# Last attention's first pass: reordering the parts of the second chunk, the sigmoid, the splits and the entries

## The chip, the cores and the metric

The kernel runs as one program on the 8 cores of one Trainium2 chip. Cores 2c and 2c+1 hold image c of the batch; each computes the whole of the shared stages and its own half of the query rows. The cores never talk to each other. The metric is the device time of one execution in microseconds (us), which is that of the slowest core.

## The reference

Four layers run one after the other on an input of 4 x 64 x 64 x 128: an attention whose softmax runs over queries, a channel attention with cosine energies, a neighbourhood-attention block with its MLP, and a gated residual block with causal attention. The change is inside the last one, whose reference is:

```python
c1 = conv_same(jax.nn.elu(x), W1, b1)
c2 = conv_same(c1, W2, b2)
a, b = jnp.split(c2, 2, axis=-1)
c3 = a * jax.nn.sigmoid(b)
f = c3.reshape(B, N, C)
q = f @ Wq + bq
k = f @ Wk + bk
v = f @ Wv + bv
dot = jnp.einsum('bnd,bmd->bnm', q, k) / scale
mask = jnp.tril(jnp.ones((N, N), jnp.float32), -1)
dot = dot - (1.0 - mask) * 10000000000.0
dot = dot - jnp.max(dot, axis=-1, keepdims=True)
e = jnp.exp(dot) * mask
probs = e / (jnp.sum(e, axis=-1, keepdims=True) + 1e-10)
atten = jnp.einsum('bnm,bmd->bnd', probs, v)
```

N is 4096 and C is 128; q and k have 4 columns, v has 16.

## The kernel before

The last layer (`gated_conv_attention`) keeps the image in 8 chunks of 8 image rows (512 pixels). It has three stretches. First the ELU and the first convolution run chunk by chunk. Then comes the stretch that the change edits, here called the first pass: the second convolution, the gate, the projections to q, k and v, and the row maxima of the scores. Last comes the second pass, which makes the scores again, exponentiates them and multiplies them with the values.

In the first pass the second convolution is done in five blocks, `BLOCKS = [(0, 2), (2, 2), (4, 2), (6, 1), (7, 1)]` (first chunk, count), called b0 to b4. Vertically it is a short-convolution scheme: each block has four sums of rows (planes), and each plane gives one "point" for the gate half and one for the value half. GpSimd makes a plane (L2038), ScalarE rounds it to its high half (`split_plane`, L2300), GpSimd subtracts for the low half (L2043), and TensorE multiplies: a point is 9 matmuls (L79 to L81), 512 columns wide in blocks of two chunks and 256 wide in blocks of one. The points run in the order 1, 2, 0, 3 (`ORDER`), first those of the gate, then those of the value half ("a"). ScalarE copies point 1 out (`take_middle`, L2310); VectorE combines it with point 2 (`begin_sums`, L2491 and L2492), adds point 0 (`end_even`, L2499) and takes off point 3 (`end_odd`, L2506). ScalarE takes the sigmoid of the gate (L2358), VectorE multiplies the halves (`multiply`, L2516), and c3 of the block's chunks is there. `select_own` (L2461, L2465) then picks the core's own query rows of a chunk.

The chunks of block b are projected during block b+1 (`projected_in`): in b1 chunks 0 and 1, in b2 chunks 2 and 3, in b3 chunks 4 and 5, in b4 chunk 6, and chunk 7 after the blocks. A projection is two matmuls on TensorE, k and q (`project`, L2136), two copies with bias on ScalarE (`copy_projected`, L2319), and a split in three bfloat16 parts: ScalarE rounds k and q to parts (L2331), VectorE subtracts them (`subtract_parts` step 0, L2454), ScalarE rounds the rest, VectorE subtracts again (step 1), and ScalarE writes the last rounding into q_stack and k_stack (`stack`, L2334, L2335). Single buffers `qk` and `part` serve all chunks, so a chunk's copies wait for the stack of the one before. The values are a projection of their own (`project_values`, L2142; `split_values`, L2470 to L2476 on VectorE).

The row maxima are a list of entries `FIRST`: entry i is one score tile of 128 queries by up to 512 keys, one matmul on TensorE (`first`, L2160, plus a mask matmul on the diagonal, L2163) and one reduction on VectorE (`maximum`, L2425). There are 72 of them, 2(g+1) for chunk g, numbered by chunk: chunk 0 has 0 and 1, chunk 1 has 2 to 5, chunk 2 has 6 to 11, chunk 3 has 12 to 19, chunk 4 has 20 to 29, chunk 5 has 30 to 41, chunk 6 has 42 to 55, chunk 7 the rest. Entry i needs the stack of its chunk, and one of three score banks: it waits until VectorE has reduced entry i-3. Two further entries turn the finished maxima round and split them (L2434 to L2443).

Every engine works through its instructions in the order in which the Python loops write them. The orders on TensorE, ScalarE and VectorE are written out by hand, and semaphore counts tie them together. `ENTRIES` says, for each block, how many entries are issued during the gate points, during points 2 and 0 of the value half, and after point 3; `share(entries, k, n)` is the k-th of n parts. The work banks rotate over three (`begin`: use u waits until the owner of use u-3 has copied it out).

Of the kernel before, what the change touches and what calls it, by code (L numbers as in the profile page):

```python
# [18 lines left out]
HW = 64  # L19
# [1675 lines left out]
POINTS = 4  # L1695
# [68 lines left out]
def gated_conv_attention(nc, x, work_tok, y, early, ahead):  # L1764
# [22 lines left out]
    with ExitStack() as ctx:  # L1787
# [107 lines left out]
        ENTRIES = ((0, 0, 0), (0, 2, 2), (2, 6, 4), (4, 6, 3), (6, 6, 3))  # L1895
# [6 lines left out]
        left_first = ahead_of[placed:]  # L1902
        PLANES_AT = {2: [(0, 0), (0, 1)], 3: [(0, 2), (0, 3)], 5: [(1, 0), (1, 1)], 6: [(1, 2), (1, 3)]}
# [176 lines left out]
        def _(pe):  # L2080
# [99 lines left out]
            for b in range(len(BLOCKS)):  # L2180
                to_project = projected_in(b)
                for n, k in enumerate(ORDER):
                    point("gate", b, k, share(gate_first[b], n, POINTS - 1) if n < POINTS - 1 else [])
                    if n == 2:
                        for g in to_project[:1]:
                            project(g)
# [10 lines left out]
            for i in share(left_first, 0, 2):  # L2197
# [4 lines left out]
            for i in share(left_first, 1, 2):  # L2202
# [77 lines left out]
        def _(act):  # L2280
# [39 lines left out]

            def stack(g):
                before = 2 * len(STACKS) * g
                for step in range(2):
                    for k, name in enumerate(STACKS):
                        n = "qk".index(name)
                        if step == 0:
                            copied(act, (name, g))
                        else:

                            act.wait_ge(rest_ready, before + k + 1)  # L2330
                        act.activation(part[:, n, 0:WIDTH[name]], qk[:, n, 0:WIDTH[name]], ACT.Copy).then_inc(part_ready, 1)  # L2331

                act.wait_ge(rest_ready, before + 2 * len(STACKS))
                act.activation(q_stack[:, g * WIDTH["q"]:(g + 1) * WIDTH["q"]], qk[:, 0, 0:WIDTH["q"]], ACT.Copy)  # L2334
                act.activation(k_stack[:, g * CHUNK:(g + 1) * CHUNK], qk[:, 1, :], ACT.Copy).then_inc(stacked, 1)  # L2335

# [10 lines left out]
            for b in range(len(BLOCKS)):  # L2347
                to_project = projected_in(b)
                take_middle("gate", b)
                for g in to_project[:1]:  # L2350
                    copy_projected(g)
                    stack(g)
                if 2 <= b + 1 < len(BLOCKS):
                    split_plane(b + 1, 0)
                    split_plane(b + 1, 1)
                copied(act, ("gate", b, 3))
                rows = gate[:, :, 0:pairs_of(b) * HW]
                act.activation(rows, rows, ACT.Sigmoid).then_inc(gate_ready, 1)  # L2358
                take_middle("a", b)
                for g in to_project[1:]:  # L2360
                    copy_projected(g)
# [395 lines left out]
```

## Time and profile before

| | |
|---|---|
| time, median of 3 runs | 970.2 us (968.88 to 972.22) |
| the profiled execution | 968.7 us, of which the span of the slowest core (core 4) is 966.8 us |
| spans of the 8 cores | 961.3 to 966.8 us |
| TensorE / VectorE / ScalarE / GpSimd busy over the span | 89% / 69% / 51% / 35% |
| mean granted TensorE clock, core 4 | 0.951 of 2.4 GHz |

The span runs from a core's first to its last instruction; the 1.9 us beside it lie around it. The first pass of the last layer lies between 741 and 891 us of the span of core 4, the second pass between 891 us and the end. All rows are of core 4, with times in us from the start of its span.

### The profile page before, as it was taken

The page shows a single profiled execution, that of the slowest core. Times are in us where ns is not written, and L with a number is a line of the kernel's source. Part 1 is how long each engine was busy: PE and PEld are TensorE (multiplying, and loading weights), DVE is VectorE, ACT ScalarE, POOL GpSimd, SP SyncE. Part 2 cuts the span into 40 slices and gives each one's busy share as a digit, 9 for nine tenths or more (in the row PEclk, how much of TensorE's full clock was granted, in tenths as well). Part 3 has the DMA queues.
Part 4 walks back from the last instruction along what each step waited for, and adds up shares of the span by engine and source line. Part 5 has one row for each costly group of instructions (what it writes and reads, how often), then busy time and mean ns, then how long its engine had stood idle before and what let it go on. Part 6 is the DMA issues. An engine that isn't in the chain of part 4 may idle for free. (4 is left out here: it accounts for less than half of the span.)

```text
span 966.8 us, 13691 instructions; the slowest of 8 cores (961.3 to 966.8 us)
## 1 busy us (share of the span) xinstructions
PE 862.1 (89%) x4862; PEld 591.7 (61%) x4862; DVE 666.5 (69%) x1326; ACT 494.6 (51%) x831; POOL 337.9 (35%) x313
## 2 busy tenths in 40 slices
PE   6879999999999799999877897499799987777997
PEld 3545555555555678888655786399677765552553
DVE  2568989898986865455796775674652466778775
ACT  3468888788884622223253775353132333413775
POOL 0056666666765001100037873040668032100000
PEclk9789999999999999999998999799899999986999
DMA  5000000000000100000255451400000000000000
GB/s 117 1 1 1 1 0 1 1 1 0 1 1 0 31 0 1 1 1 1 44 134 157 145 156 53 123 2 1 1 1 0 1 1 1 0 1 0 12 12 22
DMA packets 39250, 24.80 MB, mean 26 GB/s; under 512 B 2832, under 2 KB 38288, under 8 KB 39184
## 3 DMA queue, kind: packets, MB, share of 16 engines
q1 hardware_dynamic: 38640, 23.68, 9.2%
q8 instruction: 39, 0.64, 0.3%
q10 hardware_dynamic: 544, 0.26, 0.1%
q14 instruction: 27, 0.22, 0.1%
HBM read 18.68 MB, written 8.91 MB: 29 GB/s over the span
## 5 line engine op out<-in xcount | busy, mean ns | idle before, releaser
L394 POOL TENSOR_TENSOR l_exps_low<-l_exps,l_exps_high 128x512 fp32r<-128x512 f32 x128 | 161.2, 1287 | 74.7 <-ACT l_exps_high L343 74.6
L411 DVE TENSOR_SCALAR_CACHE_REDUCE l_exps<-l_score 128x1024 f32<-128x1024 f32 x128 | 151.4, 1219 | 7.1 <-PE l_score L204 7.0
L331 ACT ACTIVATE l_exps<-l_exps,l_neg_max 128x4096 f32<-128x4096 f32 x32 | 119.0, 3718 | 3.0 <-DVE l_neg_max L416 0.3
L343 ACT ACTIVATE l_exps_high<-l_exps 128x512 fp32r<-128x512 f32 x128 | 75.6, 623 | 53.1 <-PE l_work L227 36.2
L227 PE MATMUL l_value<-l_exps,l_h_scaled 128*128 128x512 f32 x150 | 76.5, 591 | 0.0
L436 DVE TENSOR_TENSOR l_x_ch<-l_x_ch,l_value 128x512 f32<-128x512 f32 x70 | 48.0, 686 | 17.0 <-PE l_value L227 15.8
L79 PE MATMUL l_value<-l_exps_high,l_tok_low 128*128 128x512 f32 x128 | 53.8, 421 | 3.7 <-DVE l_exps_low L868 2.6
L727 ACT ACTIVATE l_plain<-l_energy 128x512 f32<-128x512 f32 x40 | 23.9, 599 | 62.1 <-PE l_energy L616 26.5
L2378 ACT ACTIVATE l_exps<-l_score 128x512 f32<-128x512 f32 (+3 forms) x80 | 40.9, 542 | 28.7 <-PE l_score L2229 21.1
L227 PE MATMUL l_work<-l_exps,l_h_scaled 128*128 128x512 f32 x106 | 55.0, 601 | 0.2 <-ACT l_h_scaled L352 0.2
L79 PE MATMUL l_work<-l_ahead_plane_high,l_ahead_w_low 128*128 128x512 f32 (+1 forms) x120 | 51.7, 430 | 3.7 <-ACT l_exps L2310 3.7
L204 PE MATMUL l_score<-l_g_stack,l_f_stack 64*128 64x512 f32 x256 | 49.4, 457 | 4.4 <-issue 2.7
L2160 PE MATMUL l_score<-l_k_stack,l_q_stack 128*128 128x512 bf16 (+1 forms) x72 | 32.2, 464 | 22.6 <-DVE l_maxima L2425 16.6
L204 PEld LDWEIGHTS l_score<-l_g_stack,l_f_stack 64*128 64x128 f32 x256 | 19.9, 187 | 51.2 <-issue 47.4
L79 PE MATMUL l_value<-l_exps_high,l_h_low 128*128 128x512 f32 x75 | 50.2, 670 | 0.0
L81 PE MATMUL l_value<-l_exps_high,l_tok_high 128*128 128x512 f32 x128 | 50.2, 392 | 0.0
L80 PE MATMUL l_value<-l_exps_low,l_tok_high 128*128 128x512 f32 x128 | 50.0, 391 | 0.0
L2425 DVE TENSOR_REDUCE l_maxima<-l_score 128x1 f32<-128x512 f32 (+1 forms) x72 | 43.0, 651 | 5.2 <-PE l_score L2160 4.6
L80 PE MATMUL l_work<-l_ahead_plane_low,l_ahead_w_high 128*128 128x512 f32 (+1 forms) x120 | 43.3, 361 | 0.0
L81 PE MATMUL l_work<-l_ahead_plane_high,l_ahead_w_high 128*128 128x512 f32 (+1 forms) x120 | 43.3, 361 | 0.0
L1308 ACT ACTIVATE l2a_turned<-l2a_turn 98x512 f32<-98x512 f32 x64 | 33.7, 606 | 18.1 <-PE l2a_turn L1216 17.9
L594 POOL MEMSET l_l2a_dense<- 128x1568 f32 x6 | 8.5, 1411 | 90.5 <-PE l_energy L81 78.8
(312 smaller groups left out, 2197.9 us busy)
## 6 DMA issues: line engine op xcount, KB each, us to landing
l2a_v_tile<-l_v_regions SPq DMA_DIRECT2D x32, 196.0 KB
l_v_regions<-l_v SPq DMA_DIRECT2D x16, 168.0 KB
l_y<-whole_tok_b SPq DMA_DIRECT2D x8, 256.0 KB, 3.5
whole_tok_a<-l_y SPq DMA_DIRECT2D x4, 512.0 KB, 6.1
l_v<-l2a_n_tok SPq DMA_DIRECT2D x8, 256.0 KB
l2b_w_stage<-in_l_w SPq DMA_DIRECT2D x1, 1152.0 KB, 9.0
whole_tok_a<-in_x SPq DMA_DIRECT2D x2, 512.0 KB, 8.1
out<-whole_tok_b SPq DMA_DIRECT2D x4, 256.0 KB, 2.3
```

What stands on the lines that cost most here:

```text
L79: pe.matmul(out, left[1], right[0], start=start, stop=False)
L80: pe.matmul(out, left[0], right[1], start=False, stop=False)
L81: return pe.matmul(out, left[0], right[0], start=False, stop=stop)
L204: mm = pe.matmul(score_ps[i % 2][:, half * CHUNK:(half + 1) * CHUNK], f_stack[rows, t * P:(t + 1) * P], g_stack[rows, a:a + CHUNK], start= ...
L227: pe.matmul(out, h_scaled[:, pair % H_RING, :], exps[:, (GROUP * pair + 1) % RING, c * CHUNK:(c + 1) * CHUNK], start=False, stop=last).the ...
L331: act.activation(exps[:, slot, :], exps[:, slot, :], ACT.Exp, bias=neg_max[:, slot:slot + 1], accum_out=total[:, slot:slot + 1]).then_inc( ...
L343: act.activation(exps_high[:, i % HALVES, :], exps[:, t % RING, c * CHUNK:(c + 1) * CHUNK], ACT.Copy).then_inc(exps_high_ready, 1)
L394: pool.tensor_tensor(exps_low[:, i % HALVES, :], exps[:, t % RING, c * CHUNK:(c + 1) * CHUNK], exps_high[:, i % HALVES, :].bitcast(F32), A ...
L411: dve.tensor_scalar(exps[:, slot, q * QUARTER:(q + 1) * QUARTER], score_ps[i % 2][:, :], 1.0, None, ALU.mult, ALU.max, accum_out=quarter_m ...
L436: dve.tensor_tensor(out, out, sum_bank(pair, c), ALU.add).then_inc(value_added, 1)
L2378: act.activation(full_exps(i), score_ps[i % 3][:, skip:CHUNK], ACT.Exp, scale=SCALE4).then_inc(exp_ready, 1)
L2425: dve.tensor_reduce(maxima[:, t, c:c + 1], ps[:, 0:wide], AX.X, ALU.max).then_inc(first_used, 1)
```

## The change

Nothing is computed that was not computed before; instructions change places on three engines.

- Entries: `ENTRIES` changes. The shares issued with the gate points go from points 1, 2 and 0 to points 2, 0 and 3 ("a point later"); VectorE reduces the first share before `end_even` and the other two after it, ahead of `subtract_parts` of the block's first chunk and of `end_odd`. b1 issues 5 entries in place of 4, b2 11 for 12, b3 11 for 13, b4 15 as before; 14 in place of 12 are left after the blocks.
- Parts of the second chunk (b1 to b3): VectorE does `subtract_parts` step 0 ahead of `begin_sums("a")` and step 1 right behind it. Before, step 0 came after the first share of value entries and the split of the values, and step 1 after `end_even("a")`.
- ScalarE: `stack` is cut in `make_parts` and `stack`. Between the two roundings of a chunk there now stand one split of the next block's planes, or the sigmoid (`open_gate`) where the block projects two chunks. The sigmoid so moves from ahead of `take_middle("a")` to behind it in b1 to b3. In b4 it stays where it was.
- After the blocks: TensorE issues 2 of the left entries ahead of the projection of chunk 7 (before: 6 of 12), the other 12 behind it. VectorE reduces 5 ahead of the first subtraction, 3 between the two, and 6 behind the second one, ahead of `split_values`.

The diff:

```diff
-        ENTRIES = ((0, 0, 0), (0, 2, 2), (2, 6, 4), (4, 6, 3), (6, 6, 3))
+        ENTRIES = ((0, 0, 0), (0, 2, 3), (1, 6, 4), (4, 3, 4), (6, 6, 3))
...
+        LEFT_AHEAD, LEFT_AT = 2, (5, 8)
...
-                    point("gate", b, k, share(gate_first[b], n, POINTS - 1) if n < POINTS - 1 else [])
+                    point("gate", b, k, share(gate_first[b], n - 1, POINTS - 1) if n > 0 else [])
...
-            for i in share(left_first, 0, 2):
+            for i in left_first[:LEFT_AHEAD]:
                 first(i)
             for g in chunks_of(last_block):
                 project(g)
                 project_values(g)
-            for i in share(left_first, 1, 2):
+            for i in left_first[LEFT_AHEAD:]:
                 first(i)
...
+            def make_parts(g, step):
+                before = 2 * len(STACKS) * g
+                for k, name in enumerate(STACKS):
+                    n = "qk".index(name)
+                    if step == 0:
+                        copied(act, (name, g))
+                    else:
+                        act.wait_ge(rest_ready, before + k + 1)
+                    act.activation(part[:, n, 0:WIDTH[name]], qk[:, n, 0:WIDTH[name]], ACT.Copy).then_inc(part_ready, 1)
...
+            def open_gate(b):
+                copied(act, ("gate", b, 3))
+                rows = gate[:, :, 0:pairs_of(b) * HW]
+                act.activation(rows, rows, ACT.Sigmoid).then_inc(gate_ready, 1)
...
                 take_middle("gate", b)
                 for g in to_project[:1]:
                     copy_projected(g)
+                    make_parts(g, 0)
+                    split_next()
+                    make_parts(g, 1)
+                    split_next()
                     stack(g)
-                if 2 <= b + 1 < len(BLOCKS):
-                    split_plane(b + 1, 0)
-                    split_plane(b + 1, 1)
-                copied(act, ("gate", b, 3))
-                rows = gate[:, :, 0:pairs_of(b) * HW]
-                act.activation(rows, rows, ACT.Sigmoid).then_inc(gate_ready, 1)
+                if len(to_project) < 2:
+                    open_gate(b)
                 take_middle("a", b)
                 for g in to_project[1:]:
                     copy_projected(g)
+                    make_parts(g, 0)
+                    open_gate(b)
+                    make_parts(g, 1)
+                    split_next()
                     stack(g)
-                if 2 <= b + 1 < len(BLOCKS):
-                    split_plane(b + 1, 2)
-                    split_plane(b + 1, 3)
+                    split_next()
...
-                for n in range(2):
+                for i in share(gate_first[b], 0, POINTS - 1):
+                    maximum(i)
+                end_even("gate", b)
+                for n in (1, 2):
                     for i in share(gate_first[b], n, POINTS - 1):
                         maximum(i)
-                end_even("gate", b)
-                for i in share(gate_first[b], 2, POINTS - 1):
-                    maximum(i)
                 for g in to_project[:1]:
                     subtract_parts(g, 0)
                 end_odd("gate", b)
                 for g in to_project[:1]:
                     subtract_parts(g, 1)
                     split_values(g)
+                for g in to_project[1:]:
+                    subtract_parts(g, 0)
                 begin_sums("a", b)
+                for g in to_project[1:]:
+                    subtract_parts(g, 1)
                 for i in share(value_first[b], 0, 2):
                     maximum(i)
                 for g in to_project[1:]:
                     split_values(g)
-                    subtract_parts(g, 0)
                 for i in share(value_first[b], 1, 2):
                     maximum(i)
                 end_even("a", b)
-                for g in to_project[1:]:
-                    subtract_parts(g, 1)
...
-            for i in share(left_first, 0, 2):
+            for i in left_first[:LEFT_AT[0]]:
                 maximum(i)
             for g in chunks_of(last_block):
                 subtract_parts(g, 0)
+                for i in left_first[LEFT_AT[0]:LEFT_AT[1]]:
+                    maximum(i)
                 subtract_parts(g, 1)
+                for i in left_first[LEFT_AT[1]:]:
+                    maximum(i)
                 split_values(g)
```

## Rows read from the trace of the kernel before

**Rows 1.** Windows by stretch, core 4: us, busy per engine (instructions), granted clock, DMA.
```profile
758.50:784.70 26.20, 22.88 (x104) 16.81 (x103) 15.07 (x30) 11.69 (x23) 5.42 (x5) 1.00 0.00 1
784.70:815.96 31.26, 26.23 (x115) 17.79 (x113) 20.31 (x40) 10.84 (x23) 9.56 (x12) 0.96 0.00 1
815.96:839.91 23.95, 19.01 (x113) 15.57 (x112) 17.00 (x38) 8.42 (x19) 2.71 (x4) 0.91 0.00 1
839.91:861.80 21.89, 16.97 (x105) 13.79 (x103) 17.26 (x36) 6.63 (x15) 1.33 (x2) 0.92 0.00 1
861.80:875.50 13.70, 7.49 (x23) 3.62 (x22) 9.95 (x22) 3.45 (x8) 0.00 (x0) 0.73 0.01 1
```

**Rows 2.** Waits between 758 and 892 us: total us, times, longest us.
```profile
DVE l_exps L2491 <- PE l_work L81: 17.0, 4, 5.4
ACT l_part L2331 <- DVE l_qk L2454: 17.5, 8, 5.4
DVE l_qk L2454 <- ACT l_part L2331: 9.7, 6, 2.9
```

**Rows 3.** Timeline of ScalarE in b1: start, us, [idle before <-releaser].
```profile
772.44 1.04 ACT L2358 ACTIVATE l_exps<-l_exps 128x1024 f32<-128x1024 f32 x1
773.39 0.67 ACT L2310 ACTIVATE l_exps<-l_work,l_ahead_cols 128x512 f32<-128x512 f32 x1
773.96 1.04 ACT L2319 ACTIVATE l_qk<-l_work,l_ahead_cols 128x512 f32<-128x512 f32 x2
...
779.49 0.94 ACT L2331 ACTIVATE l_part<-l_qk 128x512 bf16<-128x512 f32 x2 [3.67 <-DVE l_qk L2454]
```

**Rows 4.** Timeline of TensorE in b1 to b4 and after.
```profile
774.11 0.50 PE L79 MATMUL l_work<-l_ahead_plane_high,l_ahead_w_low 128*128 128x512 f32 x1 [1.24 <-ACT l_exps L2310]
...
783.63 0.38 PE L2160 MATMUL l_score<-l_k_stack,l_q_stack 128*128 128x512 bf16 x1 [2.08 <-ACT l_k_stack L2335]
...
791.79 1.02 PE L2136 MATMUL l_work<-whole_tok_a,l_ahead_w_k 128*128 128x512 f32 x2
...
795.23 1.05 PE L2142 MATMUL l_work<-l_ahead_w_v,whole_tok_a 128*128 128x128 f32 x8
...
812.55 0.38 PE L2160 MATMUL l_score<-l_k_stack,l_q_stack 128*128 128x512 bf16 x1 [4.00 <-ACT l_k_stack L2335]
...
868.29 1.91 PE L2136 MATMUL l_work<-whole_tok_a,l_ahead_w_k 128*128 128x512 f32 x2
```

**Rows 5.** Timeline of VectorE; each L2461 shown follows the multiply of b1, b2, b3, b4.
```profile
787.55 0.72 DVE L2461 TENSOR_SCALAR whole_tok_a<-whole_tok_a,l_ahead_own 128x256 f32<-128x256 f32 x1
...
794.63 1.15 DVE L2454 SCALAR_TENSOR_TENSOR l_qk<-l_part,l_ahead_cols,l_qk 128x512 f32<-128x512 bf16 x2 [1.39 <-ACT l_part L2331]
...
803.50 0.69 DVE L2491 TENSOR_TENSOR l_exps<-l_exps,l_work 128x512 f32<-128x512 f32 x1 [5.44 <-PE l_work L81]
...
806.85 1.14 DVE L2454 SCALAR_TENSOR_TENSOR l_qk<-l_part,l_ahead_cols,l_qk 128x512 f32<-128x512 bf16 x2
...
818.97 0.35 DVE L2461 TENSOR_SCALAR whole_tok_a<-whole_tok_a,l_ahead_own 128x256 f32<-128x256 f32 x1
...
844.21 0.35 DVE L2461 TENSOR_SCALAR whole_tok_a<-whole_tok_a,l_ahead_own 128x256 f32<-128x256 f32 x1
...
865.05 0.35 DVE L2461 TENSOR_SCALAR whole_tok_a<-whole_tok_a,l_ahead_own 128x256 f32<-128x256 f32 x1
...
872.23 1.15 DVE L2454 SCALAR_TENSOR_TENSOR l_qk<-l_part,l_ahead_cols,l_qk 128x512 f32<-128x512 bf16 x2 [2.88 <-ACT l_part L2331]
873.79 1.15 DVE L2454 SCALAR_TENSOR_TENSOR l_qk<-l_part,l_ahead_cols,l_qk 128x512 f32<-128x512 bf16 x2 [0.41 <-ACT l_part L2331]
...
881.94 8.19 DVE L2425 TENSOR_REDUCE l_maxima<-l_score 128x1 f32<-128x512 f32 x14
```

**Rows 6.** Windows of 4 us around the longest wait of TensorE.
```profile
812.00:816.00 4.00, 3.45 (x12) 2.06 (x12) 1.46 (x3) 1.02 (x3) 2.70 (x4) 0.68 0.00 0
```

**Rows 7.** Timeline of GpSimd at the end of b1.
```profile
786.38 1.73 POOL L2038 TENSOR_TENSOR l_exps<-l_image 128x256 f32<-128x256 f32 x1
```

More of the change, by code:

```diff
@@ L2319, in copy_projected @@
                     act.activation(qk[:, n, 0:WIDTH[name]], bank_of((name, g))[:, 0:WIDTH[name]], ACT.Identity, bias=col[:, 3 + n:4 + n]).then_inc(act_copied, 1)
-            def stack(g):
[L2322 to L2333, printed above, removed]
+            def make_parts(g, step):
[7 more added lines that the diff above has]
+                    act.activation(part[:, n, 0:WIDTH[name]], qk[:, n, 0:WIDTH[name]], ACT.Copy).then_inc(part_ready, 1)
+            def stack(g):
+                act.wait_ge(rest_ready, 2 * len(STACKS) * (g + 1))
                 act.activation(q_stack[:, g * WIDTH["q"]:(g + 1) * WIDTH["q"]], qk[:, 0, 0:WIDTH["q"]], ACT.Copy)
                 act.activation(k_stack[:, g * CHUNK:(g + 1) * CHUNK], qk[:, 1, :], ACT.Copy).then_inc(stacked, 1)
+            def open_gate(b):
+                copied(act, ("gate", b, 3))
+                rows = gate[:, :, 0:pairs_of(b) * HW]
+                act.activation(rows, rows, ACT.Sigmoid).then_inc(gate_ready, 1)
             for g in range(3):
@@ L2348, in _, with split_next @@
                 to_project = projected_in(b)
+                splits = iter(range(POINTS) if 2 <= b + 1 < len(BLOCKS) else ())
+                def split_next():
+                    for n in splits:
+                        split_plane(b + 1, n)
+                        return
                 take_middle("gate", b)
@@ L2361, in _ @@
                     copy_projected(g)
+                    make_parts(g, 0)
+                    open_gate(b)
+                    make_parts(g, 1)
+                    split_next()
                     stack(g)
-                if 2 <= b + 1 < len(BLOCKS):
-                    split_plane(b + 1, 2)
-                    split_plane(b + 1, 3)
+                    split_next()
             for g in chunks_of(last_block):
                 copy_projected(g)
+                make_parts(g, 0)
+                make_parts(g, 1)
                 stack(g)
@@ L2564, in _ @@
                 subtract_parts(g, 0)
+                for i in left_first[LEFT_AT[0]:LEFT_AT[1]]:
+                    maximum(i)
                 subtract_parts(g, 1)
+                for i in left_first[LEFT_AT[1]:]:
+                    maximum(i)
                 split_values(g)
-                if g == chunks_of(last_block)[0]:
-                    for i in share(left_first, 1, 2):
-                        maximum(i)
             for g in chunks_of(last_block):
```

## The prediction

> **What bounds the kernel now.** I read the windows by stretch first, cut at the starts of the blocks on TensorE [rows 1]. From b1 to the projection of chunk 7 no engine is full. The five stretches last 117.0 us; VectorE works 79.6 of them (15.07 + 20.31 + 17.00 + 17.26 + 9.95) and TensorE 92.6. VectorE thus stands still for 37.4 us and TensorE for 24.4. From then on VectorE alone sets the end: its last 14 reductions follow each other without a gap, 8.19 / 14 = 0.585 us each [rows 5], and the second pass starts behind them. So the question is not work but waiting: how much earlier does VectorE finish the same reductions? The table of waits says what is waited for [rows 2]: VectorE waits 17.0 us for the second value point (`begin_sums`), ScalarE 17.5 us for a subtraction before it can round the second parts, VectorE 9.7 us for the parts; TensorE waits 2.08 and 4.00 us for a stack [rows 4]. The timelines show this as one loop per block: project, copy, round, subtract, round, subtract, stack, entries. The second chunk's loop is the slow one, because its two subtractions stand far back in VectorE's order.
>
> **How I count.** Along the new orders I walk each block, with the durations of the rows and a few hundredths of a microsecond from engine to engine. The milestone is the end of a block's multiply, where the first L2461 behind it starts: before at 787.55, 818.97, 844.21 and 865.05 [rows 5]. A reduction issued more or less by then counts 0.6 us.
>
> **b1.** Nothing differs up to the stack of chunk 0. Then ScalarE did two splits, the sigmoid (0.95 us) and only then `take_middle`, at 773.39 [rows 3], so TensorE began its second value point at 774.11 after waiting 1.24 us [rows 4]. With the sigmoid behind, `take_middle` ends at about 772.3 and the point starts at 772.5, when the projection of chunk 1 is over: 1.6 us. The copies of chunk 1 then start at 772.5 in place of 773.96 [rows 3]. Copies and first rounding take 1.8 us (1.04 and 0.94, the rounding by the row of the second one, less the overlap [rows 3]); VectorE, whose next instruction is now this subtraction, does it at 774.3 to 775.4, `begin_sums` to 776.5, and step 1 to 777.6. Before, ScalarE got to its second rounding only at 779.49, after waiting 3.67 us [rows 3]. The stack is there at 778.6, ahead of entry 2, which waited 2.08 us until 783.63 [rows 4]. The block ends on TensorE near 781.1 and its multiply at 783.9: 3.65 us earlier, with one reduction more done: **4.25 us**.
>
> **b2.** The edit of the entries costs here. Entry 5 now stands behind the third matmul group of gate point 3, and VectorE must reduce it before the first subtraction of chunk 2. The point ends 3.44 us after the projection begins (791.79 to 795.23 [rows 4]); its matmuls and the reduction add 1.1, so the subtraction starts 4.5 us after the projection, where it started 2.84 us after it (794.63 [rows 4, 5]). Queued behind it are `end_odd`, step 1, chunk 2's stack and, on ScalarE, `take_middle`. The stack is 1.5 us later, but the two splits and the sigmoid (about 1.5 us together) no longer stand between it and `take_middle`: the second point, and `begin_sums` at 11.7 us after the projection (803.50 - 791.79 [rows 4, 5]), come out where they were. So the first half gains nothing, and with the projection at 787.6 `begin_sums` is at 799.3. In the second half the subtraction that stood 3.35 us behind `begin_sums` (806.85 [rows 5]) falls into VectorE's wait of 5.44 us ahead of it, at 798.0; step 1 follows at 800.5, and chunk 3's stack is there at 802.6 instead of 812.5. The wait of 4.00 us at 812.55 [rows 4] goes. In its place TensorE waits about 1.4 us for the reduction of entry 6, which step 1 now holds back: 2.6 us net. Behind the old wait the granted clock fell to 0.68 over 4 us [rows 6], at its lower level of 1.2 GHz for part of them; some 3.4 us of work there is about 2.0 at 2.4 GHz: 1.4 us. The multiply ends at 810.7, 8.3 us earlier: **4.0 us** from this block.
>
> **b3.** The points are half as wide, so the loop weighs more and VectorE is nearly full. The third share holds the first subtraction again, by about 1.9 us, and is paid by splits and sigmoid as in b2. VectorE's wait ahead of `begin_sums` (about 5 us, one of the four of [rows 2]) shrinks to about 2, since one entry instead of three lies in the second point and step 0 of chunk 5 is done in the wait; smaller waits give 0.7. Multiply ends at 831.0, 13.2 us earlier, with two reductions fewer: 12.0 in all, **3.7 us** here.
>
> **b4.** Only chunk 6 is projected. Entries 29 to 32 fill the time in which VectorE waited about 2 us for the first parts, one of six such waits that sum to 9.7 us [rows 2]. The wait for `take_middle` behind the sigmoid stays, since b4 keeps that order. Multiply ends at 849.0, 16.05 earlier less 1.2 us: 14.85, **2.85 us** here.
>
> **The last projection.** It was issued 3.2 us after c3 was there, behind six entries (865.05 to 868.29 [rows 4, 5]); now it goes at once, and VectorE's 2.88 us in front of 872.23 is filled by reductions. But entry 44 now stands behind projection and values on TensorE, and these run at the lower clock (1.91 us for k where 1.02 was enough [rows 4]): it lands some 4.2 us after the start, while VectorE has `select_own` and two reductions (2.1 us) to do. It waits 2.1 us where it waited 2.88 and 0.41 [rows 5]: **1.15 us**. With TensorE at 2.4 GHz there, 1.7 us more would be saved, the lower bound.
>
> **What could not be read off.** Splits now come earlier, and GpSimd's plane work runs under other VectorE instructions. The trace shows the price: a `select_own` step took 0.72 us while GpSimd worked and 0.35 us alone [rows 5, 7]. In b1 GpSimd now works under the two subtractions of chunk 0, of 1.07 us each. None of it to a doubling is 0 to 2.1 us; `take_middle` has 0.2 us of slack, so 0 to 1.9. On the other side the select of b1 gets free of GpSimd (0.6). I take 0.5 us of loss, near the half overlap. The moved ScalarE splits (0.3 to 0.5 us each) lie in waits for a subtraction, which were up to 3.67 us [rows 3]; without that cover they would cost their own length, as they did before.
>
> **Sum.** 4.25 + 4.0 + 3.7 + 2.85 + 1.15 - 0.5 = 15.5 us. The profiled execution, 968.7 us, would become 953.2. It lies 1.5 us below the median of 970.2, so I forecast **954.7 us**. This leaves 37.4 - 16 = 21 us of VectorE's waiting, and TensorE's 24.4 us of idle time is more than is taken from it.
>
> **Rivals.** (a) The second chunk's parts come later than I walk, by 1.5 us in each of b1 to b3; VectorE then stands at step 0 and `begin_sums`, the bank and point 3 behind it are late by as much: 4.5, and another 1 for the held first subtraction, 960. For it: VectorE waits 1.39 and 2.88 us for parts already [rows 5]. Against: ScalarE is busy 11.69 of 26.20 us in b1 and less later [rows 1]. 0.14.
> (b) GpSimd's work doubles the subtractions wherever they meet: 2 us more than I took, 956.7. For it: the doubled step [rows 5]. Against: later planes are half as wide. 0.08. The Trainium skill (Perfetto Trace Analysis, Optimizing Scalar/DVE Operations) says that GpSimd and VectorE share an SBUF read port, so that work put on both at once may not help. By that rule the earlier splits give back part of what they win, and this case's rows agree in the one place where both are seen.
> (c) Slower: TensorE falls to 1.2 GHz and stays there through b3 and b4, because one long wait is replaced by many short ones. Its work there is 36.0 us at a mean clock of 0.915 [rows 1], 32.9 at full and 65.8 at half, against 45.8 us that the two stretches last: 20 us lost, 8.3 won in b1 and b2, about 982. It begins to cost once the mean is below 0.84 (32.9 / 39.3), and the kernel is slower than before from 0.61 down. For it: the clock did fall behind the 4 us wait [rows 6]. Against: in b1, with waits of 1.24 and 2.08 us, it stayed at 1.00 [rows 1]. 0.04. The Trainium skill (TensorE: Matmul & The Clock Gate, A second HAM failure mode: psum-queue depth-cycling) tells of a kernel whose TensorE idled briefly between groups and whose clock swung between its levels; b1 here speaks against that.
> (d) The moves do nothing together: the stack comes earlier, but VectorE's wait only moves to the held subtraction. About 970. 0.04.
>
> **Numbers.** Forecast (951 to 958) 0.70, (a) 0.14, (b) 0.08, (c) 0.04, (d) 0.04. Range: from 954.7 less 1.7 for the clock, 0.5 for no loss to GpSimd and 2 for a walk that is too careful, 950.5, to just above (a), 962. What a measurement of this kernel can tell from no change is about 0.3%, 2.9 us: faster 0.92, same 0.04, slower 0.04.
>
> **What would show it.** In the changed profile: multiply ends near 784, 811, 831 and 849; entries behind point 3 of b1 and b2 no longer wait for a stack; ScalarE's wait for a subtraction ahead of the second rounding falls from 5.4 us to under 1 in b2 and b3; the first subtraction of chunk 2 starts 4.5 us after its projection; 14 reductions of 0.585 us start near 866 and the second pass keeps its length. I am wrong if `begin_sums` of b2 is later than 800, if VectorE waits over 3 us at step 0, or if the clock of b3 and b4 is under 0.84.

## The result, and the profile after

The changed kernel takes 958.82 us (median of 20 runs) where the kernel before takes 969.94: a ratio of 0.9887, 95% interval 0.9877 to 0.9897, by which it is 11.0 us less. Forecast were 15.5 us less and 954.7 us.

In some executions of any kernel here one die runs for a while at a lower clock, which cores 4 to 7 did not do in any profile used below. So beside times I compare the length of the first pass on these four cores: from the end of b0's multiply to the end of the copy that turns the last maxima (L2434 before, L2452 after). It does not depend on when a core reaches the pass. The median of these four cores falls from 129.9 to 118.8 us: 11.1, all of the gain in time. All eight cores lay between 127.3 and 131.3 before and lie between 118.6 and 119.0 now.

The stretches of core 4 after the change, cut at the same places as [rows 1] (columns as there):

```profile
756.35:781.20 24.85, 23.87 (x108) 17.51 (x108) 19.83 (x32) 11.58 (x23) 9.61 (x8) 1.00 0.00 1
781.20:807.83 26.63, 24.26 (x108) 16.43 (x108) 19.89 (x37) 10.72 (x23) 6.03 (x9) 1.00 0.00 0
807.83:830.15 22.32, 17.52 (x109) 13.43 (x110) 18.82 (x39) 10.08 (x23) 4.58 (x6) 1.00 0.00 1
830.15:850.86 20.71, 17.25 (x103) 14.23 (x104) 17.30 (x36) 5.10 (x11) 0.00 (x0) 0.92 0.00 1
850.86:861.04 10.18, 5.94 (x22) 2.47 (x22) 9.02 (x19) 2.81 (x6) 0.00 (x0) 0.92 0.00 0
```

They last 104.7 us in place of 117.0. VectorE stands still for 19.8 us (37.4 before): 17.6 less. But its busy time has risen from 79.6 to 84.9 us, although these stretches hold three of its instructions fewer (163 for 166). That is the first thing the forecast did not have. In b1 and b2 TensorE is now busy 23.87 of 24.85 and 24.26 of 26.63 us.

The timeline of VectorE on core 4. The L2479 answer to the L2461 of [rows 5], L2472 to L2454, L2443 to L2425:

```profile
766.64 0.68 DVE L2524 TENSOR_TENSOR l_exps<-l_exps,l_work 128x512 f32<-128x512 f32 x1
767.24 2.52 DVE L2472 SCALAR_TENSOR_TENSOR l_qk<-l_part,l_ahead_cols,l_qk 128x512 f32<-128x512 bf16 x2
769.69 0.21 DVE L2488 TENSOR_TENSOR l_v_row<-l_work,l_ahead_v_bias 128x64 f32<-128x64 f32 x1
769.93 0.93 DVE L2491 CAST l_v_ext<-l_v_row 128x64 fp32r<-128x64 f32 x1
770.89 1.23 DVE L2494 TENSOR_TENSOR l_v_ext<-l_v_row,l_v_ext 128x64 fp32r<-128x64 f32 x1
...
772.91 1.15 DVE L2472 SCALAR_TENSOR_TENSOR l_qk<-l_part,l_ahead_cols,l_qk 128x512 f32<-128x512 bf16 x2 [0.79 <-ACT l_part L2331]
...
775.17 2.08 DVE L2472 SCALAR_TENSOR_TENSOR l_qk<-l_part,l_ahead_cols,l_qk 128x512 f32<-128x512 bf16 x2
...
783.39 0.35 DVE L2479 TENSOR_SCALAR whole_tok_a<-whole_tok_a,l_ahead_own 128x256 f32<-128x256 f32 x1
...
790.88 0.69 DVE L2443 TENSOR_REDUCE l_maxima<-l_score 128x1 f32<-128x512 f32 x1 [2.94 <-PE l_score L2164]
791.49 1.14 DVE L2472 SCALAR_TENSOR_TENSOR l_qk<-l_part,l_ahead_cols,l_qk 128x512 f32<-128x512 bf16 x2
...
793.14 1.57 DVE L2472 SCALAR_TENSOR_TENSOR l_qk<-l_part,l_ahead_cols,l_qk 128x512 f32<-128x512 bf16 x2
...
797.86 1.15 DVE L2472 SCALAR_TENSOR_TENSOR l_qk<-l_part,l_ahead_cols,l_qk 128x512 f32<-128x512 bf16 x2 [2.25 <-ACT l_part L2331]
...
811.18 0.35 DVE L2479 TENSOR_SCALAR whole_tok_a<-whole_tok_a,l_ahead_own 128x256 f32<-128x256 f32 x1
...
833.11 0.35 DVE L2479 TENSOR_SCALAR whole_tok_a<-whole_tok_a,l_ahead_own 128x256 f32<-128x256 f32 x1
...
852.64 0.35 DVE L2479 TENSOR_SCALAR whole_tok_a<-whole_tok_a,l_ahead_own 128x256 f32<-128x256 f32 x1
...
868.12 8.19 DVE L2443 TENSOR_REDUCE l_maxima<-l_score 128x1 f32<-128x512 f32 x14
```

What GpSimd did at that time, in b1:

```profile
766.34 1.44 POOL L2044 TENSOR_TENSOR l_ahead_plane_low<-whole_tok_b,l_ahead_plane_high 128x512 fp32r<-128x512 f32 x1 [21.42 <-ACT l_ahead_plane_high L2301]
767.74 1.74 POOL L2039 TENSOR_TENSOR whole_tok_b<-l_image 128x512 f32<-128x512 f32 x1
769.45 1.36 POOL L2044 TENSOR_TENSOR l_ahead_plane_low<-l_exps,l_ahead_plane_high 128x512 fp32r<-128x512 f32 x1
770.77 1.27 POOL L2039 TENSOR_TENSOR whole_tok_b<-l_image 128x512 f32<-128x512 f32 x1
...
775.44 1.53 POOL L2044 TENSOR_TENSOR l_ahead_plane_low<-whole_tok_b,l_ahead_plane_high 128x512 fp32r<-128x512 f32 x1 [3.41 <-ACT l_ahead_plane_high L2301]
```

A pair of subtractions takes 1.15 us when GpSimd is idle and 2.52 and 2.08 us when its plane work runs; a 128x64 cast takes 0.93 us in place of 0.20, and the 128x64 subtraction behind it 1.23 in place of 0.22. `end_odd` (L2524), one of whose operands lies in PSUM, stays at 0.68 with GpSimd at work. The wait of 2.94 us in front of the reduction of entry 5 is the hold that the edit of the entries brings.

The waits, in the columns of [rows 2] (758 to 893 us):

```profile
ACT l_part L2331 <- DVE l_qk L2472: 8.7, 4, 2.8
DVE l_qk L2472 <- ACT l_part L2331: 6.8, 4, 2.2
DVE l_maxima L2443 <- PE l_score L2164: 2.9, 1, 2.9
```

ScalarE waits 8.7 us for subtractions where it waited 17.5; what is left stands in the first chunk of b2, b3 and b4 and in chunk 7, and at a second chunk it no longer waits. On TensorE the waits for stacks of 2.08 and 4.00 us [rows 4] have become 0.28 and none, and the forecast wait for entry 6 is there:

```profile
771.36 0.50 PE L79 MATMUL l_work<-l_ahead_plane_high,l_ahead_w_low 128*128 128x512 f32 x1 [0.63 <-ACT l_exps L2311]
778.37 0.38 PE L2161 MATMUL l_score<-l_k_stack,l_q_stack 128*128 128x512 bf16 x1 [0.28 <-ACT l_k_stack L2337]
...
802.47 0.39 PE L2161 MATMUL l_score<-l_k_stack,l_q_stack 128*128 128x512 bf16 x1 [1.44 <-DVE l_maxima L2443]
```

### The profile page after: what moved, and what is told of

The parts are those of the page before. It is cut to its first block and busy times, and to the rows that moved or that the text cites. A ratio compares the mean times of both kernels' runs of the same rounds, so it can differ in the third digit from the quotient of the medians.

```text
span 959.8 us, 13691 instructions; the slowest of 8 cores (950.5 to 959.8 us)
## 1 busy us (share of the span) xinstructions
PE 860.5 (90%) x4862; PEld 589.2 (61%) x4862; DVE 672.5 (70%) x1326; ACT 495.0 (52%) x831; POOL 338.9 (35%) x313
## 5 line engine op out<-in xcount | busy, mean ns | idle before, releaser
L727 ACT ACTIVATE l_plain<-l_energy 128x512 f32<-128x512 f32 x40 | 23.9, 599 | 62.1 <-PE l_energy L616 26.5
L204 PEld LDWEIGHTS l_score<-l_g_stack,l_f_stack 64*128 64x128 f32 x256 | 19.8, 186 | 51.3 <-issue 47.4
L2443 DVE TENSOR_REDUCE l_maxima<-l_score 128x1 f32<-128x512 f32 (+1 forms) x72 | 43.4, 652 | 6.1 <-PE l_score L2161 3.1
L1308 ACT ACTIVATE l2a_turned<-l2a_turn 98x512 f32<-98x512 f32 x64 | 34.0, 606 | 19.1 <-PE l2a_turn L1216 19.0
```

The costliest lines, as they stand in the source:

```text
L204: mm = pe.matmul(score_ps[i % 2][:, half * CHUNK:(half + 1) * CHUNK], f_stack[rows, t * P:(t + 1) * P], g_stack[rows, a:a + CHUNK], start= ...
L2443: dve.tensor_reduce(maxima[:, t, c:c + 1], ps[:, 0:wide], AX.X, ALU.max).then_inc(first_used, 1)
```

## The experiments

The table gives the ends of the multiplies of b1 to b4 and of the pass, in us after the end of b0's multiply, as medians of cores 4 to 7. In the runs of the changed kernel and its variants each core lies within 0.2 us of the median at the end of b3, except where the parts are undone (81.2 to 83.3) and where the splits come early in b1 to b3 (74.9 to 76.2).

Behind b3 the level of TensorE's clock differs between the cores of one execution. In the changed kernel b4 takes 19.5 us on cores 4 and 6, at a granted clock of 0.91, and 18.6 on cores 5 and 7, at 0.99 and 1.00. The rest of the pass takes 24.8 us on cores 4 and 6, whose last k projection takes 1.10 us (the higher level), and 26.0 to 26.1 on cores 5 and 7, where it takes 2.05 (the lower one). So a difference of about one us is better read at the end of b3 than at the end of the pass.

| kernel | b1 | b2 | b3 | b4 | pass |
|---|---|---|---|---|---|
| before | 26.6 | 58.4 | 83.4 | 103.9 | 129.9 |
| changed | 24.6 | 52.4 | 74.3 | 93.4 | 118.8 |
| before, GpSimd's plane work cut | 26.5 | 58.5 | 83.0 | 104.0 | 130.0 |
| changed, GpSimd's plane work cut | 23.3 | 50.0 | 71.1 | 90.1 | 115.6 |
| changed, second chunk's parts undone | 29.2 | 61.5 | 82.8 | 102.4 | 127.9 |
| before, second chunk's parts alone | 24.9 | 52.0 | 76.3 | 97.1 | 123.2 |
| changed, sigmoid undone | 25.5 | 54.0 | 76.5 | 96.1 | 122.2 |
| changed, splits undone | 25.4 | 52.8 | 74.8 | 93.4 | 119.5 |
| changed, later entries undone | 24.6 | 51.4 | 74.0 | 94.9 | 119.6 |
| changed, last projection undone | 24.6 | 52.4 | 74.3 | 93.4 | 120.5 |
| splits early in b1, b2 | 25.5 | 52.6 | 74.5 | 94.0 | 118.8 |
| splits early in b1 to b3 | 25.5 | 52.6 | 75.4 | 93.9 | 119.1 |
| splits clear of subtractions | 23.8 | 50.9 | 72.4 | 91.5 | 117.0 |
| the same, b2's entry a point earlier | 23.9 | 49.6 | 71.1 | 89.7 | 115.7 |

**GpSimd's work cut, in the changed kernel and in the one before.** The same edit in both:

```diff
+                wide = HW if b < 2 else 1
-                pool.tensor_tensor(plane_of(b, n), left_rows, right_rows, op).then_inc(plane_made, 1)
+                pool.tensor_tensor(plane_of(b, n)[:, :, :, 0:wide], left_rows[:, :, :, 0:wide], right_rows[:, :, :, 0:wide], op).then_inc(plane_made, 1)
...
```

(and likewise in the subtraction for the low half).

> The changed kernel, with GpSimd's plane work for b2 to b4 cut from whole rows to one column of each row (the instructions and their semaphores stay, the low halves of those planes are not computed, so that the output is not the reference's). Measure: the length of the first pass, from the end of b0's multiply to the end of the copy that turns the last maxima round (L2434 before, L2452 after): 130.2 us before and 118.6 after on core 4. Theory (port): the moved splits start GpSimd's plane work under VectorE's subtractions and casts, which take up to 2.5 us per pair in place of 1.15; this is what the forecast of 15.5 us was short of. Then the subtractions are back at 1.15 us per pair, the pass is about 115 us long and the time about 955.5 us. Rival (held): the shortfall lies in the entries held behind gate point 3 and in small waits; then the pass stays within 0.5 us of 118.6 and the time at 958.5.

> The kernel before, with the same cut of GpSimd's plane work (low halves of the planes of b2 to b4 not computed). Port theory: in the old order GpSimd ran mostly while VectorE waited or read PSUM, so little comes back: the select in b1 is 0.6 us shorter, the pass 129 to 129.5 us, the time 969 to 970 us. If GpSimd's work cost both kernels alike (then it is no reason for the shortfall), this run gains as much as the cut of the changed kernel, about 3.5 us: 966.5.

The subtractions as groups (line, operation, count | busy, mean ns | idle before), first the kernel before, then it with the cut:

```profile
L2454 DVE SCALAR_TENSOR_TENSOR l_qk<-l_part,l_ahead_cols,l_qk 128x512 f32<-128x512 bf16 (+1 forms) x32 | 18.3, 613 | 9.9 <-ACT l_part L2331 9.7
```

```profile
L2456 DVE SCALAR_TENSOR_TENSOR l_qk<-l_part,l_ahead_cols,l_qk 128x512 f32<-128x512 bf16 (+1 forms) x32 | 18.3, 612 | 8.7 <-ACT l_part L2333 8.5
```

The changed kernel, and it with the cut:

```profile
L2472 DVE SCALAR_TENSOR_TENSOR l_qk<-l_part,l_ahead_cols,l_qk 128x512 f32<-128x512 bf16 (+1 forms) x32 | 22.1, 732 | 7.0 <-ACT l_part L2331 6.8
...
L2494 DVE TENSOR_TENSOR l_v_ext<-l_v_row,l_v_ext 128x64 fp32r<-128x64 f32 x8 | 3.3, 408 | 0.3
L2491 DVE CAST l_v_ext<-l_v_row 128x64 fp32r<-128x64 f32 x8 | 3.0, 380 | 0.3
```

```profile
L2474 DVE SCALAR_TENSOR_TENSOR l_qk<-l_part,l_ahead_cols,l_qk 128x512 f32<-128x512 bf16 (+1 forms) x32 | 18.3, 613 | 9.9 <-ACT l_part L2333 9.7
...
L2496 DVE TENSOR_TENSOR l_v_ext<-l_v_row,l_v_ext 128x64 fp32r<-128x64 f32 x8 | 1.8, 225 | 0.3
L2493 DVE CAST l_v_ext<-l_v_row 128x64 fp32r<-128x64 f32 x8 | 1.6, 201 | 0.3
```

Before, GpSimd's plane work costs the subtractions nothing (18.3 us with and without it) and the pass nothing (129.9 and 130.0). In the changed kernel it costs the subtractions 3.8 us, the two value instructions 2.9 and the pass 3.2 (118.8 to 115.6). No engine waits for GpSimd in the changed kernel's table of waits, so the cut did not gain by ending such a wait. The work itself is no burden, then, but the place where it falls. It is not the splits alone that put it there, since VectorE's subtractions moved too: with the splits back in their old places (below) the subtractions still take 20.5 us and the value instructions 4.0, 2.8 of the 6.7 us. With only the second chunk's parts moved in the kernel before they take 19.4 and 4.4. The theory of the first expectation holds in that GpSimd's work is the cause, and the rival falls; that it is a port which the two share is not shown, only that each slows the other. The time of the cut kernel before was 0.9986 of before (0.9919 to 1.0053), no difference; for the cut changed kernel only the pass can be given.

**The second chunk's parts, undone and alone.**

```diff
-                for g in to_project[1:]:
-                    subtract_parts(g, 0)
                 begin_sums("a", b)
-                for g in to_project[1:]:
-                    subtract_parts(g, 1)
...
                     split_values(g)
+                    subtract_parts(g, 0)
...
                 end_even("a", b)
+                for g in to_project[1:]:
+                    subtract_parts(g, 1)
```

> The changed kernel with one part undone: VectorE's two subtractions of the second chunk stand again behind the value entries and behind the last sum of the even row. Theory: this is the largest part of the gain, since the second rounding on ScalarE waits for the first subtraction again (5 us in b2 and b3) and TensorE for the stack: the pass 6 to 8 us longer than 118.6, the time about 966. Rival: the sigmoid's new place and the later entries carry the gain, and this part gives less than 2 us: 960.

> The kernel before, with only VectorE's two subtractions of the second chunk moved around the sums of the value half. Theory: this alone takes most of the 11 us, since it is the part whose undoing cost 9.3: pass 121 to 123 us against 129.9. Rival: with the sigmoid and two splits still ahead of the copies on ScalarE the parts come late and VectorE stands at the subtraction ahead of the sums, so that half or less is won: 125 or more.

Undone, the pass is 9.1 us longer (125.8 to 129.1 on the four cores), and TensorE's two waits for a stack are back:

```profile
781.08 0.38 PE L2161 MATMUL l_score<-l_k_stack,l_q_stack 128*128 128x512 bf16 x1 [3.40 <-ACT l_k_stack L2337]
...
812.55 0.59 PE L2161 MATMUL l_score<-l_k_stack,l_q_stack 128*128 128x512 bf16 x1 [4.01 <-ACT l_k_stack L2337]
```

Alone in the kernel before it gains 6.7 us, slightly less than was expected. This is the main part. That it brings 9.1 us beside the other edits and 6.7 without them goes with VectorE's wait ahead of step 0, in b1, b2 and b3: 4.50, 4.08 and 3.44 us when it is moved alone, where sigmoid and splits still hold ScalarE, and 0.79, 2.25 and 2.04 in the changed kernel. Undone, the kernel is even slower in b1 than before (29.2 against 26.6): without it the other edits only lengthen the loop there.

**The sigmoid, undone** (`open_gate` ahead of `take_middle("a")` in every block):

```diff
-                if len(to_project) < 2:
-                    open_gate(b)
+                open_gate(b)
...
                     make_parts(g, 0)
-                    open_gate(b)
                     make_parts(g, 1)
```

> The changed kernel with the sigmoid of b1 to b3 back ahead of the copy of value point 1. Theory: TensorE's second value point starts later by the sigmoid (0.95 us in b1 and b2, 0.5 in b3), nothing hides it: pass 120.5 to 121, time about 961. Rival: ScalarE has slack there and nothing changes: 118.6 and 958.8.

```profile
776.02 0.50 PE L79 MATMUL l_work<-l_ahead_plane_high,l_ahead_w_low 128*128 128x512 f32 x1 [1.57 <-ACT l_exps L2311]
...
801.91 0.50 PE L79 MATMUL l_work<-l_ahead_plane_high,l_ahead_w_low 128*128 128x512 f32 x1 [1.66 <-ACT l_exps L2311]
```

TensorE's waits at the second value point grow by the sigmoid, from 0.63 to 1.57 in b1 and as much in b2. By the end of b3 that makes 2.2 us, near the 2.4 that were expected. The pass is 3.4 longer, and the other 1.2 are clock: cores 4, 6 and 7 meet the lower clock in b4 (19.6 us) and again at the end (26.2), where each core of the changed kernel meets it once. Core 5 meets it in b4 alone, and its pass is 120.8 us, as expected. The last k projection on core 4, then on core 5:

```profile
858.72 1.93 PE L2137 MATMUL l_work<-whole_tok_a,l_ahead_w_k 128*128 128x512 f32 x2 [1.90 <-DVE whole_tok_a L2532]
```

```profile
852.50 1.10 PE L2137 MATMUL l_work<-whole_tok_a,l_ahead_w_k 128*128 128x512 f32 x2 [1.90 <-DVE whole_tok_a L2532]
```

Whether the edit brings the lower clock about is not shown.

**The splits, undone** (two behind the first stack, two behind the second).

```diff
                     make_parts(g, 0)
-                    split_next()
                     make_parts(g, 1)
-                    split_next()
                     stack(g)
+                split_next()
+                split_next()
```

> The changed kernel with the splits in their old places: two behind the first chunk's stack and ahead of the copy of value point 1, two behind the second chunk's stack. Port theory: the subtractions take 1.15 us per pair again, which gives back 2 to 3 us of the pass, and the two splits ahead of the copy cost 1.0 us in b1 and 0.6 in b2 and b3, so that moving them has won nothing on balance: pass 118 to 119 us (118.8 in the changed kernel). Rival: the freed ScalarE was a gain and GpSimd's price is paid either way: pass 121 or more.

119.5 against 118.8, of which 0.5 us stand at the end of b3: moving the splits has won 0.7 us at most. That the pairs would take 1.15 us again was wrong. The subtractions take 20.5 us, and one pair is longer than any in the changed kernel:

```profile
771.25 2.94 DVE L2472 SCALAR_TENSOR_TENSOR l_qk<-l_part,l_ahead_cols,l_qk 128x512 f32<-128x512 bf16 x2 [3.56 <-ACT l_part L2331]
```

It is step 0 of chunk 1, which now falls under GpSimd's work of the splits ahead of it. GpSimd's work lengthens these instructions by 2.8 us here and by 6.7 in the changed kernel, so it may have taken back what ScalarE gained; no run cuts it with the splits undone.

**The later entries, undone** (`share(gate_first[b], n, POINTS - 1)` at points 1, 2 and 0, VectorE's loops as before).

> The changed kernel with the gate entries issued at points 1, 2 and 0 again and VectorE's reductions in the old order (two shares ahead of the even sum); the counts of entries stay. Held theory of the prediction: the entry behind gate point 3 costs 1.5 to 1.9 us at the first subtraction of a block and splits and sigmoid pay for it; undone, b2 is about 1 us shorter (51.4 at its end) and b3 and b4 the same: pass about 117.8. Rival: in b3 and b4 the old places hold the projection back, because the entry ahead of it waits for a reduction (1.57 us in the kernel before): pass 119.5 to 121.

The first line is VectorE's first subtraction of b2, the second fence TensorE ahead of b3's projection:

```profile
789.84 1.58 DVE L2472 SCALAR_TENSOR_TENSOR l_qk<-l_part,l_ahead_cols,l_qk 128x512 f32<-128x512 bf16 x2 [1.55 <-ACT l_part L2331]
```

```profile
813.18 0.39 PE L2161 MATMUL l_score<-l_k_stack,l_q_stack 128*128 128x512 bf16 x1 [2.36 <-DVE l_maxima L2443]
```

b2 is 1.0 us shorter, as the prediction's hold says; b3 (22.6 for 21.9) and b4 (20.9 for 19.1) are longer by more, because the entry ahead of the projection waits for a reduction, 2.36 us in b3 and 1.98 in b4. Both theories are right in their own block, and the edit as a whole gains 0.8 us.

**The last projection, undone** (8 of the 14 left entries ahead of it, 6 behind).

```diff
-        LEFT_AHEAD, LEFT_AT = 2, (5, 8)
+        LEFT_AHEAD, LEFT_AT = 8, (8, 8)
```

> The changed kernel with the end as before: of the 14 left entries 8 ahead of the projection of chunk 7 and 6 behind it, reduced as before. Theory: VectorE waits 2.9 us for the parts again, and the projection at the end is late by the entries ahead of it; the forecast gave this part 1.15 us, the trace of the changed kernel shows 0.8 us of waiting where it had 3.3: pass 121.3. Rival: the reductions are the same in number and VectorE is full, so that nothing changes: 118.8.

```profile
861.38 1.15 DVE L2472 SCALAR_TENSOR_TENSOR l_qk<-l_part,l_ahead_cols,l_qk 128x512 f32<-128x512 bf16 x2 [2.66 <-ACT l_part L2331]
862.93 1.15 DVE L2472 SCALAR_TENSOR_TENSOR l_qk<-l_part,l_ahead_cols,l_qk 128x512 f32<-128x512 bf16 x2 [0.41 <-ACT l_part L2331]
```

The pass is 1.7 us longer where 2.5 were expected (121.3), and VectorE's two waits are those of [rows 5] again (2.66 and 0.41).

**Splits moved away from the subtractions.** First all four behind `take_middle("gate")`, in b1 and b2 or in b1 to b3:

```diff
                 take_middle("gate", b)
+                if b in (1, 2):
+                    for n in range(POINTS):
+                        split_next()
```

> The changed kernel, with the four splits of the next block's planes in b1 and b2 moved ahead on ScalarE: right behind the copy of gate point 1, where ScalarE waits 4.5 us for the projection, so that GpSimd's plane work runs while VectorE does the gate's sums, which read PSUM, or waits. b3 stays as it is. Port theory: the subtractions of b1 and b2 take 1.15 us per pair again, b1 ends 1.3 us and b2 2.3 us earlier than in the changed kernel; pass about 116.3 us against 118.8 (115.4 with the plane work cut), time about 956. Rival: the splits, now in a row, hold ScalarE until GpSimd has made planes 2 and 3, the copies of the first chunk are late and nothing is won: 118.8 or more.

> As the run with the early splits, in b3 as well. There VectorE's multiply, the selection and the gate's sums are the path that the projection waits for, and GpSimd would now run under them. Port theory: b3 gains the 0.9 us that its subtractions are longer and loses about as much on multiply and selection: pass within 0.5 us of the run without b3, 116.3. Rival: ScalarE waits 3.1 us ahead of b3's copies, and four splits with GpSimd's steps between them take 4: the copies are 1 us late and the pass is 117.3.

A miss, 118.8 and 119.1. ScalarE in b1:

```profile
762.69 0.63 ACT L2301 ACTIVATE l_ahead_plane_high<-whole_tok_b 128x512 fp32r<-128x512 f32 x1 [2.06 <-POOL whole_tok_b L2039]
765.30 0.64 ACT L2301 ACTIVATE l_ahead_plane_high<-whole_tok_b 128x512 fp32r<-128x512 f32 x1 [1.98 <-POOL whole_tok_b L2039]
765.84 1.04 ACT L2320 ACTIVATE l_qk<-l_work,l_ahead_cols 128x512 f32<-128x512 f32 x2
```

The third and fourth splits wait for GpSimd's planes, and the projection's copies behind them start at 765.84, late by 1.8 us: b1 is 0.9 longer. b2, whose planes are half as wide, is 0.7 shorter (27.1 for 27.8). In the next run b1 has two splits there and two behind the second stack, b2 four, b3 two in the first chunk (one between the roundings, one behind them) and two behind the second stack; the last run also puts b2's entry a point earlier:

```diff
+                for n in range({1: 2, 2: 4}.get(b, 0)):
+                    split_next()
...
-                    point("gate", b, k, share(gate_first[b], n - 1, POINTS - 1) if n > 0 else [])
+                    point("gate", b, k, (share(gate_first[b], n, POINTS - 1) if n < POINTS - 1 else []) if b == 2 else share(gate_first[b], n - 1, POINTS - 1) if n > 0 else [])
```

> The changed kernel with the splits put where neither ScalarE is waited for nor VectorE subtracts: in b1 two right behind the copy of gate point 1 and two behind the second stack, in b2 four behind the copy of gate point 1, in b3 two as in the changed kernel and two behind the second stack. Port theory, with the loss of the first try named (b1's copies were held until 765.84 by the fourth split): b1 ends at 23.3, b2 at 50.4, b3 at 72 us after b0's multiply, pass 116.3 us, time 956.3. Rival: GpSimd's work costs about the same wherever it lies: pass 118 to 119, time 958.8.

> The run before this one, with b2's one gate entry back at gate point 0, since its hold cost 0.95 us in b2 while b3 and b4 gained from the later entries. Both add: pass 115.4 us, time about 955.4 us, 3.4 us under the changed kernel. Rival: the two share one wait (the copy of value point 1 on ScalarE), and only the larger counts: 116.3 and 956.3.

The splits alone give 117.0 (115.7 to 118.3 on the four cores), with the entry 115.7 (115.4 to 115.9): 3.1 us less than the changed kernel, about as much as cutting GpSimd's plane work gave. At the end of b3, ahead of the clock's differences, the splits alone are 1.9 us in front of the changed kernel and with the entry 3.2. Their ratios to the kernel before are 0.9861 (0.9832 to 0.9889) and 0.9876 (0.9812 to 0.9940). Both are faster than the kernel before; the intervals hold the changed kernel's 0.9887 too, so that they beat it is shown for the pass and not for the time. The entry's 1.3 us in b2 are still there at the end of b4, but on core 4 they are gone at the end, where the last projection now met the lower clock (TensorE's k, then VectorE behind it; the run without the entry had 1.10 and 0.76 there, its cores 4 and 6 meeting the lower clock neither in b4 nor at the end, its cores 5 and 7 in both):

```profile
851.95 2.05 PE L2137 MATMUL l_work<-whole_tok_a,l_ahead_w_k 128*128 128x512 f32 x2 [1.79 <-DVE whole_tok_a L2538]
```

```profile
856.30 1.89 DVE L2447 TENSOR_REDUCE l_maxima<-l_score 128x1 f32<-128x512 f32 x3 [2.28 <-PE l_score L2161]
```

## Why the prediction was right, and where it fell short

The direction, the main part and the bottleneck were right, and the time lies in the range. The gain was 11.1 us of pass where 15.5 were forecast: 4.4 short.

- **The term that failed is the one for GpSimd.** The text allowed "0 to 1.9" us, took "0.5 us of loss", and left the later planes out because they are half as wide. The runs showed 3.2 us: 2.7 of the 4.4. Two things were wrong. The bound: a pair of subtractions went from 1.15 to 2.52 us, more than the doubling that [rows 5] show for a select, and the casts more than fourfold. The reach: pairs of 1.57 us stand in b2 and b3 too, and the subtractions of chunk 1, which had moved as well, were left out. Rival (b), given 0.08, was the right mechanism, priced too low. Its page, the Trainium skill (Perfetto Trace Analysis, Optimizing Scalar/DVE Operations), says that work shared out between GpSimd and VectorE might not help because of their shared port. The runs with the cut agree: 3.8 us of subtraction time came and went with GpSimd's work alone.
- **b1 and b2, walked without GpSimd**, were forecast to end at 23.0 and 49.8 us after b0's multiply. With the plane work cut they end at 23.3 and 50.0. The steps named there are all in the trace: the wait for entry 5 and the first subtraction behind it, step 0 of chunk 3 in VectorE's wait ahead of `begin_sums`, the new wait of 1.44 (1.4).
- **One sign of being wrong came true.** `begin_sums` of b2 starts at 799.22, but this trace reaches the end of b0's multiply 2.15 us earlier than the one before. Counted from there it is 40.4 us, where 38.4 were forecast and the limit of 800 means 39.1. With GpSimd's plane work cut it is 38.7, inside the limit: the sign shows the GpSimd term and not a fault in the order.
- **b3 and b4** were forecast to end at 70.1 and 88.1 and end at 71.1 and 90.1 with the cut: 2.0 us too hopeful. In b3 0.8 of it arise (21.1 us for 20.3); small waits that a walk with a few hundredths per step does not see may be the cause, which is not shown. b4 takes 18.6 us on two cores and 19.5 on the two with a clock of 0.91, where 18.0 were forecast. The end made up for 0.6, because the two cores with the slow b4 have the fast end. This is the other 1.4 of the shortfall; the last 0.3 is that core 4 was that much longer than the median before.
- **The last projection** was given 1.15 us; undone it costs 1.7. The forecast took its k at the lower clock. On core 4 it ran at the higher one (1.10 us), on core 5 at the lower (2.05), and there VectorE's wait was the forecast one: 2.11 us for 2.1. Compared at the lower clock, on cores 5 and 7 of the changed kernel, the end is 26.0 to 26.1 us and undone 27.1 to 27.3, so the edit itself brings 1.0 to 1.2 us, near the 1.15 of the forecast; the rest of the 1.7 is clock. The higher level is worth 1.3 us there, where the lower bound took 1.7.
- **Rivals (a), (c), (d)** did not come. VectorE waits 2.25 us at most at step 0, not over 3. The clock stayed at 1.00 through b1 to b3, where the kernel before had 1.00, 0.96 and 0.91 [rows 1]: the many short waits did not lower it, so that the Trainium skill's case of a clock swinging under short waits (TensorE: Matmul & The Clock Gate, A second HAM failure mode: psum-queue depth-cycling) is not this one.
- **The edits one by one** cost, when undone, 9.1 (parts), 3.4 (sigmoid), 0.8 (entries), 0.7 (splits) and 1.7 us (last projection). They sum to 15.7, more than the 11.1 that all bring together: they are not independent, though nearly 2 us of the sum are clock (1.2 at the sigmoid, some 0.6 at the last projection). I take it that the parts need the sigmoid out of the way; the longer waits at step 0 with the parts alone agree, but they hold the splits' share too, and no run undid both.
- **Two figures of the working were off, by little.** The 17.0 us that VectorE waits [rows 2] hold one wait of 1.02 us for a gate point. And the work behind the old wait of 4 us, 3.45 us at a clock of 0.68 [rows 6], is 2.35 at full clock: 1.1 us, not the 1.4 that went into the term of b2.

## What to carry to other kernels

When a step is moved on one engine, follow what it starts on the others: here roundings on ScalarE that moved into idle gaps released GpSimd earlier, VectorE's own subtractions moved as well, the two met, and 3.2 of 14.3 us went back. A loop of short steps across three engines is shortened by putting the step that the other engine waits for into a wait of its own engine, and the reductions that nobody waits for behind it. An edit of order that helps one block can hurt the next (entry 5 costs 1.0 us in b2, the same edit gains in b3 and b4), so try it by block.

## What the runs showed of the hardware

Under GpSimd's 128x512 plane instructions VectorE's subtractions with two SBUF tensors took up to 2.2 times as long (2.6 times with the splits undone), a 128x64 cast 4.6 times and a 128x64 subtraction 5.6 times, while a sum with one operand in PSUM stayed at 0.68 us; GpSimd's own instruction took up to 1.74 us where the same one in the kernel before, beside an idle VectorE, took 1.27:

```profile
773.23 1.27 POOL L2038 TENSOR_TENSOR whole_tok_b<-l_image 128x512 f32<-128x512 f32 x1
```

The pair that took 2.52 us lost 1.37 us to its neighbours, about the length of one plane instruction. Two short instructions show more. The cast at 769.93 and the 128x64 subtraction at 770.89 each began while a GpSimd instruction was running, and ended at 770.86 and 772.12, 0.05 and 0.08 us after it (770.81 and 772.04): they lasted until it was over. The Trainium skill (SBUF — State Buffer, SBUF: two separate sides) says that a VectorE instruction with two SBUF inputs, or in a two-port mode, and a GpSimd instruction that reads SBUF take one pair of ports by turns, whichever starts first for its whole length. The two ends, the 1.37 us and the untouched sum with its PSUM operand agree with that. The cast has one SBUF input, and no run here shows whether it is in such a mode.

The cores of one execution met the two levels of TensorE's clock differently in the same instructions: the last k projection took 1.10 us on cores 4 and 6 and 2.05 on cores 5 and 7 of the changed kernel. In the changed kernel each of these cores paid once, either in b4 (19.5 for 18.6 us) or at the end (26.1 for 24.8), so that their passes differ by 0.4 us; with the splits clear of the subtractions two cores paid twice and two not at all, 118.3 against 115.7. What decides between the two is not shown.
